# Two cross-attention layers: an earlier wait for the first tile's query stack, and 16 unread products in place of 34

### What is the reference?

```python
# layer 0: 16 heads of 32, normed query and context
q_norm, c_norm = rmsnorm(query, g_q), rmsnorm(context, g_c)
Q, K, V = q_norm @ Wq, c_norm @ Wk, c_norm @ Wv          # split into heads
attn = softmax(where(mask, Q K^T * hd**-0.5, -inf))
y = rmsnorm(query + (attn V) @ Wo, g_out)
# layer 1: 8 heads of 16, then a feed-forward pair
X = y + softmax((y @ W_q) (ctx @ W_k)^T / sqrt(16)) (ctx @ W_v) @ W_o
out = relu(X @ w1.T + b1) @ w2.T + b2 + X
```

### What does the change do?

The queue waits for step `vr` in place of `vvr` before the twelve transfers of the first stack. A wait for `vvr` is put ahead of the stores of layer 1's values and keys, further down the list. In stage `a` of tile 0, `keep_busy` runs 16 products instead of 34; tile 1 keeps its 26.

```diff
             load_keys0(0)
-            sp.wait_ge(pre_pe, PRE_PE.upto(0, "vvr"))
+            sp.wait_ge(pre_pe, PRE_PE.upto(0, "vr"))
             for n in range(3):
                 stack0(0, n)
             stack_max0(0)
             sp.wait_ge(values_out, 16 * (B + 1))
             load_values0(0)
+            sp.wait_ge(pre_pe, PRE_PE.upto(0, "vvr"))
             store_values1()
             store_keys1()
...
                 if q == 0 and early(a):
-                    keep_busy(bank, (34, 26)[a])
+                    keep_busy(bank, (16, 26)[a])
```

### Where does the old version spend its time?

One profiled execution on the slowest core, in us unless ns is written; L12 is line 12 of the kernel. 1 busy time (PEld: TensorE's weight loads), 2 busy tenths in 40 slices (PEclk: granted clock), 3 DMA queues, 4 the chain that ended last, 5 costly groups with the idle time before them and its releaser, 6 DMA issues.

```text
span 1469.2 us, 25767 instructions
## 1 busy us (share of the span) xinstructions
PE 1409.2 (96%) x8042; PEld 567.1 (39%) x8042; DVE 1012.2 (69%) x1901; ACT 635.4 (43%) x1185; POOL 355.7 (24%) x315
## 2 busy tenths in 40 slices
PE   4898999999999999999999999999999999999988
PEld 3343344343434334343434434343434434342423
DVE  6737786858677686858667685858768685865544
ACT  5532635444353535444353545435253545424321
POOL 7211214132212314121221414122121413220211
PEclk9899999999999999999999999999999999999999
DMA  9664321413332320413232230323242130121000
GB/s 326 118 188 120 98 44 65 105 34 109 80 100 56 122 47 35 118 49 109 58 121 56 94 74 29 105 67 109 50 130 56 65 104 29 40 69 43 15 26 29
DMA packets 95106, 120.96 MB, mean 82 GB/s; under 512 B 18656, under 2 KB 56032, under 8 KB 95072
## 3 DMA queue, kind: packets, MB, share of 16 engines
q1 hardware_dynamic: 93200, 118.81, 28.6%
q10 hardware_dynamic: 1872, 1.72, 0.4%
HBM read 66.41 MB, written 22.22 MB: 60 GB/s over the span
## 4 chain that ended last, share of the span: by engine, by line
PE 80%; DVE 11%; ACT 5%; issue 3%; DMA 1%; SPq 0%; POOL 0%; ACTq 0%; DVEq 0%
PE pair L1457 49%; PE pair L1559 4%; PE pair L1599 3%; PE pair L1603 3%; PE pair L1615 3%; PE pair L1470 3%; PE pair L1585 3%; DVE XH L1139 3%; PE pair L1664 2%; DVE XT L1134 2%; ACT Pr L849 2%; DVE ybuf L1118 2%; PE pair L1683 1%; PE pair L1699 1%; PE pair L1703 1%
## 5 line engine op out<-in xcount | busy, mean ns | idle before, releaser
L1457 PE MATMUL pair<-XH,W 128*128 128x512 f16 x1536 | 356.0, 379 | 1.6 <-DVE XH L1189 1.1
L1088 DVE TENSOR_REDUCE mx<-pair 128x2 f32<-128x308 f32 x512 | 227.9, 468 | 63.7 <-PE pair L1559 61.6
L1457 PEld LDWEIGHTS pair<-XH,W 128*128 128x128 f16 x1536 | 149.9, 98 | 169.3 <-DVE XH L1189 2.3
L1457 PE MATMUL pair<-AO,WO 128*128 128x512 f16 x768 | 198.0, 379 | 1.0 <-POOL AO L677 0.9
L1457 PE MATMUL pair<-AT,WQ 128*128 128x512 f16 x768 | 191.6, 379 | 0.5 <-DVE mx L1088 0.5
L677 POOL TENSOR_TENSOR AO<-ybuf,AO 128x512 f16<-128x512 f32 x64 | 83.3, 1312 | 447.1 <-ACT AO L819 447.1
L805 ACT ACTIVATE Pr<-pair 128x512 f32<-128x512 f32 x256 | 139.9, 593 | 72.4 <-PE pair L1585 70.3
L684 POOL TENSOR_TENSOR xres<-xres 128x512 f32<-128x512 f32 x48 | 61.4, 1279 | 425.0 <-ACT xres L823 424.9
L1152 DVE TENSOR_REDUCE mx<-pair 128x2 f32<-128x308 f32 x256 | 113.0, 474 | 44.3 <-PE pair L1664 43.0
L1559 PE MATMUL pair<-img,Qs 128*128 128x308 f16 x512 | 134.2, 297 | 7.7 <-DVE Qs L1082 3.4
L849 ACT ACTIVATE Pr<-pair 128x512 f32<-128x512 f32 x160 | 88.3, 593 | 60.4 <-PE pair L1688 52.8
(11 more groups left out here) (177 smaller groups left out, 1955.4 us busy)
## 6 DMA issues: line engine op xcount, KB each, us to landing
Qst<-Qs SPq DMA_DIRECT2D x192, 128.0 KB, 2.5
xin<-x SPq DMA_DIRECT2D x16, 1024.0 KB, 5.5
xt_in<-xt SPq DMA_DIRECT2D x16, 1024.0 KB, 7.0
xres<-xt SPq DMA_DIRECT2D x16, 1024.0 KB, 8.9
out<-outb SPq DMA_DIRECT2D x64, 256.0 KB, 2.0
Q1st<-Q1s SPq DMA_DIRECT2D x192, 32.0 KB, 5.6
img<-stacks_d SPq DMA_DIRECT2D x12, 154.0 KB, 3.3
values_d<-Pr ACTq DMA_DIRECT2D x1, 1344.0 KB, 5.0
```

Of the source, the lines that this page charges most:

```text
L1088: dve.tensor_reduce(mx[:, s, 4 * m + 2 * half:4 * m + 2 * half + 2], ring_f[bank_f(f"m{n}")][:, 0:UNIT].rearrange("p (h k) -> p h k", h=2) ...
L1457: ins = pe.matmul(dst, lhs(p, c), rhs(q, c), start=c == 0 and n == 0, stop=c == chunks - 1 and n == len(PASSES) - 1)
```

### What were the times without the change?

| | before |
|---|---|
| median of 3 runs | 1472.39 us (1470.73 to 1473.55) |
| profiled execution | 1470.89 us, its span 1469.2 us |
| TensorE (PE) busy | 1409.2 us, 96% of the span |
| VectorE (DVE) busy | 1012.2 us, 69% |
| ScalarE (ACT) busy | 635.4 us, 43% |
| GpSimd (POOL) busy | 355.7 us, 24% |
| chain that ended last | PE 80%, DVE 11%, ACT 5%, issue 3%, DMA 1% |
| unread products in the chain (PE L1470) | 3% |

### What did the forecast say?

TensorE, busy for 96% of the span, was taken to bound the kernel, its chain of waits running through the stack's transfers. Scores 4.0 us sooner less 0.4 us gave 3.6 us off 1472.4: 1468.8 us, 8 in 10 between 1466.8 and 1471.3.

### Faster or slower?

New time over old: 1.0022, so close to no change.

The changed kernel takes 1474.97 us (median of 11 runs, 1473.81 to 1476.91), the kernel before on the same chip 1471.45 us (1469.92 to 1473.55). The ratio is 1.0022, 95% interval 1.0013 to 1.0031: slower by 0.2%, 3.5 us, where 3.6 us less were forecast.

What follows compares the result with a forecast made beforehand.

Steps and rivals of the forecast that it cites:

- a landing 0.4 us later: At the first stack's transfers in tile 0: traffic from other stores delays the landing by 0.4 us, against 4.0 us gained.
- Neither limits the other much: Before tile 0's scores: 16 unread products end at about 88.9 us, the stack lets scores begin at 89.0 us.
- The stages behind move as a block: Behind tile 0's scores: compute of TensorE, VectorE and ScalarE shifts together, so the whole 3.6 us is saved.
- The way to the other side: Before tile 0's scores: late stack idles TensorE, clock falls to 1.2 GHz, costing up to 8.7 us; slower: 0.05.

### Why was the prediction wrong?

The forecast was 3.6 us faster: the queue's twelve stack transfers would be issued 4.0 us sooner, the scores would follow as soon as 16 unread products ended, and all behind would move as a block. The kernel became 3.5 us slower.

**The main cause.** TensorE runs unread products, matmuls whose results nobody reads, to fill the time until the stack has landed: the twelve transfers with the heads of tile 0's queries, and one with its row of maxima. With 16 of them for 34 it ran out 1.98 us before the first score product could start; its granted clock then fell from 1.00 to 0.50, the level of 1.2 GHz, until about 106 us, and the work from the first score product to tile 1's first query product took 14.99 us for 10.22 us. These 4.77 us outweigh the 2.09 us that the earlier wait gave the scores, by 2.7 us, where the medians differ by 3.5 us. Of the other 0.8 us the cause stays open: a second fall of the clock, near 131 us, cost 0.72 us in the traced execution, but traces with 34 and with 28 products have it too. That it is the missing products is shown from three sides: with the wait moved alone and 34 products the kernel took 1471.16 us against 1471.59 us; with the products taken away alone 1477.04 us; with the wait moved and 28 products 1469.21 us against 1471.21 us, a full clock, and 10.22 us again for the same work. The Trainium skill, TensorE: Matmul & The Clock Gate, section "HAM oscillation — how this bites in real kernels", tells of a kernel whose TensorE waits for transfers, is throttled for it and begins the next work at half rate; the trace here agrees in the 0.50 behind the wait, but its wait, 1.98 us, is shorter than those told of there, and the clock is still 1.00 in it and falls as the scores begin.

**The step that failed first: "a landing 0.4 us later".** The sum took the twelve stack transfers to be issued 4.0 us sooner and in their old 7.81 us, and allowed 0.4 us for the traffic beside them. The earlier start came as forecast: the first issue followed the last value product's end at once (80.14 us for 79.30 + 0.81 = 80.11 us). The way from the issue of the row of maxima to the scores kept its length too, 2.39 us for 2.38 us. But the twelve issues lasted 9.72 us, 1.91 us longer where 0.4 us was allowed, and that is the whole miss at this step: 4.0 - 1.91 is the 2.09 us that the scores won. They began 5.61 us after the first unread product, where 4.1 us were forecast (89.0 + 0.4 - 85.34). The share of busy transfer engines, 0.71 from 78 to 85 us in the kernel before, was taken to cost 0.4 us; over the stack's transfers it was 0.91 in the changed kernel. With three of ScalarE's four small stores left out the issues fell to 8.65 us, while the landing did not come sooner and the engines were 0.97 busy: that points to the engines' work in hand as the limit, of which the stack itself is a large part, but it rests on one trace, and with none of them left out the row of maxima landed 5.4 to 6.1 us after the first unread product in four traces, against 6.2 us here. How much of the 1.91 us each other transfer costs stays open; with the large store cut from 1344 to 336 KB the issues lasted 8.97 us and TensorE still waited 1.80 us in the trace. The Trainium skill, DMA: Bandwidth & Descriptors, section "Issuing engines are not separate DMA queues", says that transfers started by different engines run on the same transfer engines and interleave; the stack's transfers on SyncE's queue, beside the stores on ScalarE's, agree with that, at a median of 3.2 us from issue to landing for 2.5 us in the kernel before.

**"Neither limits the other much"**, said of the 16 products and the stack, failed with it. It hung on the same landing: the products lasted 3.63 us, as forecast (3.5 us), and the last of the twelve stack transfers landed 1.7 us behind their end.

**"The stages behind move as a block".** This was said of all work behind the scores. It holds where the clock is kept: with 28 products the scores and tile 1's first query product both came 1.48 us sooner on the profile's time (91.56 for 93.04 us, 101.78 for 103.26 us). In the changed kernel the scores won 2.09 us and the work behind them lost 4.77 us.

**The way to the other side** was named rightly, idle time and a fall to 1.2 GHz, and its price bounded at 8.7 us; it was 4.77 us. A slower kernel got a chance of 0.05. The unread products were counted as a filler whose length had to match a wait; in the traces they also hold the clock for the score stage, in which TensorE waits for ScalarE between the products (in the trace of before 0.48, 0.22 and 0.27 us between 93.04 and 97.46 us). That these waits add to the one ahead is argued and not shown: with 26 products the clock fell only about 2.9 us into the scores. What in the execution decides whether a small gap trips the clock stays open: with the wait moved and 26 products the wait for the stack was 0.38 us in a traced run that lost the clock, and eight of eleven runs ended between 1468.07 and 1470.65 us at a mean clock of 0.994 to 0.996, as if they had kept it. The Trainium skill, TensorE: Matmul & The Clock Gate, section "What's actually happening", says of the clock's rise in a run of products that its point varies from run to run with where the first product falls; a fall that varies likewise would fit the spread of this variant, and no run here shows such a phase.

### What carries over to other kernels?

Products that nobody reads are worth what the clock behind them is worth: before any are taken away, see in the trace when the awaited transfer lands, and let them reach past it, here 28 and not 16. An earlier issue is an earlier landing only if the transfer engines have room in the whole stretch, so sum the work that is in flight there and do not shift the old landing by the new start. And a saving of a few microseconds ahead of a sparsely worked stage must be set against that stage at half clock, 4.8 us here.

### What was not expected of the hardware?

- A wait of 0.38 us, ahead of score products with gaps between them, was followed by 0.50 of the clock in one traced execution; a stretch without that wait kept 1.00.
- The same stage of the kernel, about as idle in both traces, kept the clock in one and lost it in the other: in the kernel before TensorE worked 0.66 us of 124 to 126 us and 1.00 was granted behind it, in the changed kernel 0.62 us of 128 to 130 us and 0.50 was granted behind it.
- The stack's issues take 0.60 us each alone and up to 1.13 us in the changed kernel, beside ScalarE's four, which take 2.92 us for 1.86 us. That two queues issue at once is not all of it: ScalarE's four are issued by 83.85 us, and the three issues of the stack from 83.86 us still take 0.95, 0.92 and 0.81 us. Whether ScalarE's stores, still under way, stretch them, no run here separates. Rows of the chain of waits:

```profile
82.69 1.13 SPq L494
...
83.86 0.95 SPq L494
...
87.97 0.60 SPq L494
```
